# Row fetches of a graph network moved ahead and packed per edge, and filters computed inside the reverse sum phase

## The diff under test

In the order stage GpSimd fetches the rows of x at both ends of each edge, 125 edges at a time and in the edges' first order, into a ring of ten buffers; each buffer is stored to a table in DRAM with one row of three parts per edge, to which ten DMAs add the edge attributes. The loop of the order stage is unrolled with a new timetable, its ramp is in 16-bit integers, and the rank is reduced straight into its place. The enter stage then fetches one packed row per edge, stores the attributes in sorted order as `edge_rows`, and applies the norm with ScalarE in place of VectorE. The layers have ten message buffers in place of five. The reverse sums and the filters become one stage, `phase_reverse`, in which the filters are made for two tiles at a time from plain loads of `edge_rows`; the factor 0.5 of the filter is folded into the weights and bias. The diff, cut to its core:

```diff
...
+            nc.vector.tensor_scalar(b[:, B_FILT, :], rows[:, FILT, :], 0.5, None, ALU.mult).then_inc(vec, 1)
+            nc.vector.tensor_scalar(c.wgf[:, 1, :], c.wgf[:, 1, :], 0.5, None, ALU.mult)
...
-    DV = ["lo", "hi", "before", "rank", "kept"]
+    DV = ["lo", "hi", "before", "rank"]
     AC = ["turned bf16", "turned f32", "histogram"]
     PE = ["turned", "same", "rank"]
-    STAGES = ["one-hot", "turn", "turned", "same", "before", "snapshot", "add", "look", "keep"]
+    STAGES = timetable(36, {"one-hot": 3, "turn": 5, "turned": 6, "same": 12, "snapshot": 14, "before": 20, "add": 21, "look": 26, "keep": 33})
...
-        ramp = w.one("ramp", [P, NHI])
+        ramp = w.one("ramp", [P, NHI], U16)
...
+        ends = w.one("ends", [EDGE_ROWS, PAIRS, 2, D])
+        fetched, packed, attributes_packed = ([w.sem(f"{n}{i}") for i in range(PAIRS)] for n in ("fetched", "packed", "attributes"))
+        packed_rows = d["packed"].rearrange("(p t) c -> p t c", t=TILES)
...
+                for i in range(PAIRS):
+                    rows = slice(i * (N_EDGES // PAIRS), (i + 1) * (N_EDGES // PAIRS))
+                    sp.dma_start(d["packed"][rows, 2 * D:3 * D], a["edge_attr_128"][rows]).then_inc(attributes_packed[i], 16)
+                for t in range(TILES):
+                    i, n = t % PAIRS, t // PAIRS
+                    sp.wait_ge(fetched[i], 32 * (n + 1))
+                    sp.dma_start(packed_rows[:, t, 0:2 * D], ends[:, i, :, :].rearrange("p u d -> p (u d)")).then_inc(packed[i], 16)
+                for i in range(PAIRS):
+                    sp.wait_ge(attributes_packed[i], 16)
+                    sp.wait_ge(packed[i], 16 * TILES // PAIRS)
...
+                pool.wait_ge(loaded, 48)
+                for t in range(TILES):
+                    i, n = t % PAIRS, t // PAIRS
+                    if n:
+                        pool.wait_ge(packed[i], 16 * n)
+                    for side, k in enumerate((BY_SRC, BY_DST)):
+                        gather(pool, ends[:, i, side, :], a["x"], keys[0:EDGE_ROWS, k, t:t + 1], c.bound[N_NODES - 1]).then_inc(fetched[i], 16)
...
+                        dve.wait_ge(dve_done[l], count(DV, j - 1, "rank"))
                     nc.vector.tensor_tensor_reduce(product[l][:, :], work[l][:, 0:NHI], onhi[l][:, :], 1.0, 0.0,
-                                                   ALU.mult, ALU.add, found[l][:, :]).then_inc(dve_done[l], 1)
-                    dve.wait_ge(dve_done[l], count(DV, j, "rank"))
-                    nc.vector.tensor_copy(column(rank[:, k], t), found[l][:, :]).then_inc(dve_done[l], 1)
-
-                rounds(dve, STAGES, {"one-hot": onehot, "before": before, "keep": keep}, n_rounds, FEW)
+                                                   ALU.mult, ALU.add, rank[:, k, t:t + 1]).then_inc(dve_done[l], 1)
+
+                rounds(dve, STAGES, {"one-hot": onehot, "before": before, "keep": keep}, n_rounds, FEW, unrolled=True)
...
@@ -1570,13 +1594,13 @@
...
-    DV = ["stats", "mean", "equal", "rstd", "h", "own"]
-    AC = ["root", "hT", "message"]
+    DV = ["stats", "mean", "rstd", "shift", "equal", "own"]
+    AC = ["root", "h", "hT", "message"]
     PE = ["turn", "products", "degree"]
-    STAGES = ["load", "", "", "norm", "equal", "rstd", "h", "turn", "hT", "products", "degree", "own", "store"]
+    STAGES = timetable(75, {"load": 2, "norm": 7, "rstd": 13, "keys": 17, "keep": 25, "shift": 26, "h": 29, "turn": 34, "equal": 42, "hT": 48, "products": 61, "degree": 64, "message": 69, "store": 71, "own": 74})
     with ExitStack() as ctx:
         w = Work(nc, ctx, "enter")
-        x, h, hT, message = w.sb("x", [P, 2, D]), w.sb("h", [P, 2, D]), w.sb("hT", [P, 2 * P]), w.sb("message", [P, D])
...
-                        pool.wait_ge(dve_done[l], count(DV, j - 1, "h"))
-                        pool.wait_ge(kept[l], 16 * j)
-                    for i in range(2):
-                        gather(pool, x[l][:, i, :], a["x"], index_of(c.rec[BY_DST], AT(l, j), R_SRC + i), c.bound[N_NODES - 1])\
-                            .then_inc(loaded[l], 16)
+                        pool.wait_ge(act_done[l], count(AC, j - 1, "h"))
+                        pool.wait_ge(kept[l], 32 * j)
+                    gather(pool, x[l][:, :, :].rearrange("p u d -> p (u d)"), d["packed"], index_of(c.rec[BY_DST], AT(l, j), R_EDGE),
+                           c.bound[N_EDGES - 1]).then_inc(loaded[l], 16)
...
-                    sp.wait_ge(loaded[l], 32 * (j + 1))
-                    sp.dma_start(tile_rows(d["kept"], AT(l, j)), x[l][:, :, :]).then_inc(kept[l], 16)
+                    sp.wait_ge(loaded[l], 16 * (j + 1))
+                    sp.dma_start(tile_rows(d["kept"], AT(l, j)), x[l][:, 0:2, :]).then_inc(kept[l], 16)
+                    sp.dma_start(tile_rows(d["edge_rows"], AT(l, j)), x[l][:, 2, :]).then_inc(kept[l], 16)
...
-                def apply(l, j):
+                def shift(l, j):
                     dve.wait_ge(act_done[l], count(AC, j, "root"))
                     norm.invert(l).then_inc(dve_done[l], 1)
                     dve.wait_ge(dve_done[l], count(DV, j, "rstd"))
-                    if again(j):
-                        dve.wait_ge(pe_done[l], count(PE, j - 1, "turn"))
-                    norm.apply_here(h, x[l], l).then_inc(dve_done[l], 1)
+                    norm.move(l).then_inc(dve_done[l], 1)
...
+                def apply(l, j):
+                    act.wait_ge(dve_done[l], count(DV, j, "shift"))
+                    if again(j):
+                        act.wait_ge(pe_done[l], count(PE, j - 1, "turn"))
+                    norm.apply(h, x[l], l).then_inc(act_done[l], 1)
...
-                rounds(act, STAGES, {"rstd": root, "hT": relu, "own": send}, ROUNDS)
...
@@ -1709,17 +1737,17 @@
...
-    STAGES = timetable(20, {"load": 0, "sum": 6, "turn": 8, "hT": 10, "products": 12, "own": 15, "store": 17})
+    STAGES = timetable(20, {"load": 0, "sum": 6, "kept": 7, "turn": 8, "hT": 10, "products": 12, "own": 15, "store": 17})
...
-        near = w.sb("near", [P, D])
+        near, message = w.sb("near", [P, D]), w.sb("message", [P, D])
 
         half = lambda name, shape: [w.one(f"{name}{l}", shape, F32) for l in range(LANES)] * 2
-        s, hT, message = half("s", [P, 2, D]), half("hT", [P, 2 * P]), half("message", [P, D])
+        s, hT = half("s", [P, 2, D]), half("hT", [P, 2 * P])
         x0, rows_loaded = (half("x0", [P, 2, D]), w.sems("rows_loaded")) if ends else (None, None)
...
-                    if shared(l, j):
-                        act.wait_ge(stored[partner(l)], 16 * (before(l, j) + 1))
+                    if again(j):
+                        act.wait_ge(stored[l], 16 * j)
...
-def phase_edges(nc, c, d, a):
...
+EDGE_PAIRS = TILES // 2
+EDGE_BANKS = 3
...
+def phase_reverse(nc, c, d):
+
+    STAGES = timetable(70, {"load": 0, "e load0": 1, "e load1": 2, "e turn0": 12, "e copy0": 14, "e products0": 16, "e tanh0": 18,
+                            "e turn1": 19, "e filter0": 20, "e store0": 21, "e copy1": 22, "e products1": 23, "compare": 24,
+                            "e tanh1": 25, "e filter1": 27, "multiply": 28, "e store1": 29, "keep": 32, "store": 36})
+    order, inv, table = BY_SRC, c.inv[BY_SRC][1], d["reverse"]
     with ExitStack() as ctx:
+        w = Work(nc, ctx, "rev")
+        msg, equal, sums = w.sb("msg", [P, SET, D]), w.sb("equal", [P, SET, P]), w.sb("sums", [P, SET, D])
+        keys = w.sb("keys", [P, SET, P], U16)
         bank = w.banks("bank")
+        key_row = d["key_rows"][order]
+        loaded, got, stored = w.sems("loaded"), w.sems("got"), w.sems("stored")
+        compared, multiplied, kept = w.sems("compared"), w.sems("multiplied"), w.sems("kept")
+        v = Work(nc, ctx, "edges", EDGE_BANKS)
+        e, eT, g, f = (v.sb(n, [P, 2, D]) for n in ("e", "eT", "g", "f"))
+        e_bank = v.banks("bank")
+        e_loaded, turned, copied, produced, gated, filtered, e_stored = (v.sems(n) for n in (
+            "loaded", "turned", "copied", "produced", "gated", "filtered", "stored"))
+
+        def both(stage, work):
+
+            def half(i):
+                def go(l, j):
+                    q = 2 * AT(l, j) + i
+                    work(q, q % EDGE_BANKS, q // EDGE_BANKS)
+                return go
+            return {stage + "0": half(0), stage + "1": half(1)}
+
+        def pair_rows(table, q):
+            return table[2 * q * P:2 * (q + 1) * P].rearrange("(u p) d -> p u d", p=P)
+
         with nc.Block() as block:
+            @block.sync
+            def _(sp):
+                def load(l, j):
+                    if again(j):
+                        sp.wait_ge(compared[l], j)
+                    g_ = AT(l, j)
+                    sp.dma_start(keys[l][:, :, :].rearrange("p u e -> p (u e)"), key_row[g_ * SET * P:(g_ + 1) * SET * P].partition_broadcast(P))\
+                        .then_inc(loaded[l], 16)
+
+                def store(l, j):
+                    sp.wait_ge(kept[l], j + 1)
```

(173 more changed lines are left out.)

1 line of the change is left out of this document (removed).

## The program it belongs to

```python
edge_index = jnp.stack([src, dst])
h = jnp.maximum(_layernorm(x, axis=-1), 0.0)
x = x + _L0_gnn_ref(h, edge_index, ...)            # 3 SAGE layers: segment_sum(h[src], dst) * inv_deg @ W_l + h @ W_r
h = jnp.maximum(_layernorm(x, axis=-1), 0.0)
x = x + _L1_gnn_ref(h, edge_weight, src, dst, ...) # GRU on weighted means of h[src] at dst and of h[dst] at src
h = jnp.maximum(_layernorm(x, axis=-1), 0.0)
x = x + _L2_gnn_ref(h, edge_attr_128, ...)         # messages = sigmoid(e @ W_gate + b_gate) * (e @ W_filt + b_filt) * node_hidden[dst]
h = jnp.maximum(_layernorm(x, axis=-1), 0.0)
x = x + _L3_gnn_ref(h, edge_index, ...)            # segment_sum(x[src], dst) @ W_neigh + x @ W_self
```

## The kernel as it stood

| | |
|---|---|
| median of 3 runs | 4584.24 us (4582.95 to 4590.02) |
| the profiled execution | 4590.29 us, span 4588.6 us |
| mean granted TensorE clock | 0.784 of full speed |
| PE busy | 3426.4 us, 75% |
| DVE busy | 2935.2 us, 64% |
| ACT busy | 2343.2 us, 51% |
| POOL busy | 2654.6 us, 58% |
| DMA | 377.19 MB, 82 GB/s over the span |

### Profiler output for the unedited kernel

How to read it: one execution, slowest core, us unless ns; L and a number is a source line. 1 busy time by engine, 2 the same in 40 slices (tenths; PEclk the granted TensorE clock), 3 DMA queues, 4 the chain that set the end, 5 groups by cost and what they waited for, 6 DMA issues and landing times. The chain is left out here.

```text
span 4588.6 us, 74982 instructions
## 1 busy us (share of the span) xinstructions
PE 3426.4 (75%) x14775; PEld 2137.0 (47%) x14775; DVE 2935.2 (64%) x14017; ACT 2343.2 (51%) x6659; POOL 2654.6 (58%) x2628
## 2 busy tenths in 40 slices
PE   3887999999999957657566204398999996377752
PEld 1443666666666535546445103344555554233332
DVE  4886888888888758645455684123666664176641
ACT  2555999999999812234223482222666664122210
POOL 2002888888888657426142351655666665677766
PEclk8998999999999956579678556555999997555555
DMA  0000111111111165469655656422333333433342
GB/s 25 0 0 22 42 43 46 46 46 46 46 43 45 38 110 149 129 148 90 174 120 154 133 116 177 116 73 64 79 80 79 78 80 81 110 92 92 91 108 73
DMA packets 532597, 377.19 MB, mean 82 GB/s; under 512 B 132828, under 2 KB 483455, under 8 KB 532422
## 3 DMA queue, kind: packets, MB, share of 16 engines
q1 hardware_dynamic: 418678, 252.25, 19.5%
q0 software_dynamic: 60944, 97.02, 13.4%
q10 hardware_dynamic: 52800, 26.22, 2.0%
HBM read 217.82 MB, written 159.56 MB: 82 GB/s over the span
## 5 line engine op out<-in xcount | busy, mean ns | idle before, releaser
L1509 POOL TENSOR_TENSOR dense_rstd<-dense_mv,power 125x4 f32<-125x4 f32 x400 | 420.5, 1053 | 468.7 <-DVE dense_mv L1505 466.1
L1531 ACT ACTIVATE dense_h<-dense_x,dense_shift,dense_rstd 125x128 f32<-125x128 f32 x1600 | 658.0, 489 | 47.3 <-DVE dense_shift L1518 47.3
L634 POOL DMA_INDIRECT layer_near<-into,rec_by_dst x200 | 200.4, 1002 | 355.9 <-POOLq L62 223.1
L1499 DVE BATCH_NORM_STATS2 dense_stats<-dense_x 125x6 f32<-125x128 f32 x1600 | 348.9, 281 | 14.0 <-DMA dense_x<-x 3.4
L634 POOL DMA_INDIRECT gru_out<-from,rec_by_dst x200 | 207.6, 1038 | 176.3 <-PE gru_right L1561 152.9
L634 POOL DMA_INDIRECT dense_near<-starts,entry x200 | 226.4, 1132 | 47.7 <-issue 44.3
L634 POOL DMA_INDIRECT enter_x<-x,rec_by_dst x200 | 199.9, 1000 | 86.7 <-issue 56.7
L405 PE MATMUL dense_bank<-ident,dense_h 125*128 125x125 f32 x1600 | 228.6, 274 | 27.3 <-ACT dense_h L1531 25.3
L634 POOL DMA_INDIRECT filter_near<-from,rec_by_dst x200 | 208.6, 1043 | 64.4 <-issue 60.7
L405 PEld LDWEIGHTS dense_bank<-ident,dense_h 125*128 125x128 f32 x1600 | 188.0, 143 | 87.1 <-issue 50.2
L442 PE MATMUL dense_bank<-dense_gT,whhT 128*128 128x500 f32 x400 | 212.5, 613 | 13.5 <-ACT dense_r L506 6.7
(11 more groups left out here) (394 smaller groups left out, 10735.4 us busy)
## 6 DMA issues: line engine op xcount, KB each, us to landing
into<-sums ACTq DMA_DIRECT2D x100, 256.0 KB, 2.8
dense_x<-x SPq DMA_DIRECT2D x100, 224.0 KB
out<-dense_y SPq DMA_DIRECT2D x100, 224.0 KB
sum_msg<-message SPq DMA_DIRECT2D x75, 256.0 KB
kept<-enter_x SPq DMA_DIRECT2D x100, 128.0 KB
message<-layer_message SPq DMA_DIRECT2D x200, 64.0 KB, 2.0
layer_x<-kept SPq DMA_DIRECT2D x100, 128.0 KB
kept<-gru_own SPq DMA_DIRECT2D x100, 128.0 KB
```

Source lines behind the costliest of these rows:

```text
L634: return pool.indirect_dma_start(out=out, out_offset=None, in_=table, in_offset=bass.IndirectOffsetOnAxis(ap=index, axis=0), bounds_check= ...
L1499: last = v.bn_stats(self.stats[l][:, i, 0:6], src[:, i, :])
L1509: return pool.tensor_tensor(self.rstd[l][:, :], self.mv[l][:, :, 1], c.power[0:self.p, 0:self.u], ALU.pow)
L1531: last = self.nc.scalar.activation(out[l][:, i, :], src[:, i, :], ACT.Relu, bias=self.shift[l][:, i:i + 1], scale=self.rstd[l][:, i:i + 1])
```

## On the chip

Run time went down by 5.4%.

The changed kernel took 4343.59 us (median of 4 runs, 4335.24 to 4348.01) beside 4587.13 us for the kernel before on the same chip: a ratio of 0.9464, 95% interval 0.9449 to 0.9480, so 243.5 us less. The profiled execution took 4335.24 us, its span is 4333.6 us.

What follows compares the result with a forecast made beforehand. Four stages run one after another, each with its own limit (GpSimd's fetches, TensorE or message buffers), so savings add up: 55 + 55 + 90 + 25 = 225 us, and 4584 - 225 = about 4360 us, range 4270 to 4430.

Steps and rivals of the forecast that it cites:

- The forecast for the merged stage: Merged reverse sums and filters: TensorE's 221 us the limit at clock 0.50, 90 us less; a rising clock up to 80 more.
- Order stage: Order stage: dropping 200 copies and giving GpSimd 200 fetches makes GpSimd the limit, 260 us of fetches, 55 us less.
- the price of a fetch: Order stage: each of GpSimd's 200 fetches takes 1.3 us with its issue, as in the enter stage, 260 us in all.
- Enter stage: Enter stage: 100 fetches in place of 200 need 130 us of GpSimd; TensorE ends it at about 215, 55 us less.
- TensorE would be next: Enter stage: with fetches halved, TensorE, busy 204 us of 271 at clock 0.59, ends it at about 215 us.
- Layers: Layers: twice the message buffers free ScalarE's 181.8 us of store waits, but fetches and TensorE are close behind: 25 us less.
- The other side: Order stage: random fetches and strided stores collide in HBM, over 550 us instead of 265, total about 4640; slower had chance 0.01.

## Looking back

### Why the prediction came out right, and what its steps missed

**The sum.** 4360 us (4270 to 4430) was forecast, 225 us less than before; 4343.59 us was measured, 243.5 us less (ratio 0.9464). Direction and range held, but the terms did not: two were too large, by 51 and 23 us, and two too small, by 79 and 22 us. That the sum came within 20 us is in part luck, since these errors largely cancel.

**The main cause.** The reverse sums and the filters ran one after the other and now run together; that stretch went from 365.3 to 196.3 us, 169.0 of the 255.0 us between the profiled executions. With the same new code run as two stages again the kernel took 4516.18 us, and the stretch 368.2 us, as much as before. So the gain is the overlap, and a higher TensorE clock that came only with it: run as two stages both were at 0.50 again. How much of the gain is the clock's was not measured. An estimate: at 0.50 TensorE was busy for 51 and 152 us in the two stages, 203 us together, so without the rise the merged stage would have taken at least some 55 us more than its 148. The overlap needs the attributes as plain loads: with them fetched by GpSimd inside the merged stage the kernel took 4474.95 us, since GpSimd's 200 fetches of 1.3 us then fill the stage (273 us in place of 148).

**The step that was mis-sized there.** The forecast for the merged stage took TensorE as its limit, 221 us at the lower of its two clock levels, and so 90 us less, with up to 80 more if the clock rose. It rose: the granted clock was 0.50 in both stages before and 0.89 in the merged one, the matmuls of the reverse sums took 275 ns in place of 421, TensorE needed only 119 of 148 us, and the limit was GpSimd's 100 fetches, 130 us. The term was 169 us.

**Order stage, forecast 55 us less, measured 4.5.** That GpSimd becomes the limit was right. The failed step was the price of a fetch: 1.3 us each was read from the fetches of the enter stage, but those write 128 partitions and these write 125. Such a fetch occupied GpSimd for 1272 ns in place of 997, so 200 of them went on until 389, long after VectorE had ended at 333. With 128 partitions in the same fetches, three of the indices out of bounds, they took 997 ns, the last began at 338.0, and the kernel took 4293.23 us; the order stage was then 54 us shorter than before, close to the forecast's 55. The Trainium skill (DMA: Bandwidth & Descriptors, section "Why a DMA increments its semaphore by 16 and not by 1") says that a DMA is spread over the largest number of engines up to 16 that divides the slowest dimension of both its access patterns, with an exception for some direct copies; by that rule it would be 5 engines for 125 partitions and 16 for 128, an estimate. No run here shows how many engines these fetches used. So why 125 partitions cost GpSimd 275 ns more is open; that the count is the cause is shown.

**Enter stage, forecast 55 us less, measured 31.7** (26 of it in the fetches, which took 234 us in place of 260). That the 200 fetches, 1.3 us each, held it before fits their unbroken row. The failed step was that TensorE would be next at its 204 us: it was busy for 173 us of 249, the clock went from 0.59 to 0.69, and GpSimd sat waiting for row buffers, 87.9 us of it for the new store of the sorted attributes. With that store left out the kernel took 4320.08 us and the fetches 212 us in place of 234; the clock was then 0.77. Packing thus gave part of its own gain back within the stage.

**Layers, forecast 25 us less, measured 47 (47.9 less in the last layer, 1.3 more in the first).** The forecast had the ten message buffers in place of five as the cause, and that step was incomplete. In the last layer SyncE waited in order for buffers of the kept rows, 110.3 us before, and the message stores behind that wait came late, so that ScalarE waited for them. Either more message buffers or a later slot for the load of the kept rows, which the change brought too, ends that: with five message buffers again the kernel took 4339.49 us, with the load early again 4345.15 us, both as fast as the changed kernel. With both as they were before, the last layer took 221.3 us in place of 173.4; that case is known from the kernel before alone. In the first layer, without such loads, nothing was gained, although ScalarE's waits fell.

**The other side.** The fear that random fetches and strided stores would block each other in the order stage, for about 4640 us in all, didn't come true: GpSimd waited 4.8 us in all for a packed store there.

**Not taken apart.** No run takes back the new timetables, the 16-bit ramp or the norm on ScalarE, so what each gave isn't shown.

### What to carry to other kernels

Two stages that each leave most engines idle are worth merging if the one that needs GpSimd's fetches is the only one that does: prepare the other's data beforehand, so that plain loads serve it, and read the floor from the fetch count, here 100 at 1.3 us. Price an indirect DMA by a row of the same partition count. With 125 partitions, as here, filling it up to 128 with indices that are out of bounds gave 50 us; no other count was tried. A load that waits for its buffer on a queue that also carries stores delays those stores, so look at the queue's own waits before adding buffers.

### What the runs showed of the hardware

- The clock did not follow TensorE's busy share. The changed kernel at the start of the merged stage, and then the two-stage variant in the middle of its filters:

```profile
2753.00:2763.00 10.00, 4.09 (x10) 2.13 (x10) 0.81 (x4) 2.44 (x4) 6.23 (x7) 0.50 0.39 112
2763.00:2768.00 5.00, 5.00 (x17) 3.71 (x16) 0.82 (x4) 1.35 (x5) 3.78 (x5) 0.50 0.50 134
2768.00:2773.00 5.00, 4.47 (x22) 3.30 (x22) 1.65 (x6) 2.10 (x8) 3.95 (x4) 0.90 0.72 181
2773.00:2778.00 5.00, 4.32 (x23) 2.96 (x22) 1.70 (x6) 2.52 (x9) 3.92 (x4) 1.00 0.83 215
2778.00:2840.00 62.00, 51.85 (x259) 36.56 (x259) 19.69 (x71) 29.61 (x95) 47.36 (x49) 0.97 0.87 227
```

```profile
2940.00:2990.00 50.00, 43.05 (x101) 24.47 (x99) 6.18 (x15) 11.38 (x30) 0.00 (x0) 0.50 0.26 74
2990.00:3040.00 50.00, 43.19 (x100) 24.58 (x100) 6.04 (x15) 10.84 (x29) 0.00 (x0) 0.50 0.26 74
```

  In the merged stage TensorE was busy for all of the stretch of 5 us ahead of the rise; afterwards it was busy for 52 of 62 us, and the clock was near the higher level (2.4 GHz; 0.97). In the filters run alone it was busy for 43 of 50 us, and the clock was at the lower level (1.2 GHz, 0.50), as it was in the kernel before with 169 of 179 us. With attribute fetches in the merged stage it was 0.62 over the stage. What rule separates these cases isn't shown. The Trainium skill (TensorE: Matmul & The Clock Gate, Part 1) names two states of TensorE's clock, 1.2 and 2.4 GHz. The trace agrees: the matmuls of the reverse sums took 421 ns before, at a granted clock of 0.50, and 275 ns (median) in the merged stage.
- The time that GpSimd is busy with a fetch was the same for rows of 512 and of 1536 bytes: rows of 512 bytes took 997 ns (enter stage before), rows of 1536 bytes 998 ns (enter stage after). It did depend on the partition count: 125 partitions took 1272 ns, 128 took 997. The Trainium skill (Perfetto Trace Analysis, section "DMA Instruction — SWDGE (GPSIMD)") says that the profile ends such an instruction when the descriptors are written and not when the data have moved, which fits the equal times for different bytes.
- VectorE's comparison against the ramp in 16-bit integers in place of f32 took 318 ns in place of 421 at 391 elements per partition, and 240 in place of 277 at 128 (medians); in the changed kernel this was hidden behind GpSimd.
